# A fused cross-attention and routed feed-forward kernel: start-up reordered, last two feed-forward blocks interleaved by token tile

## What was changed

The loads of the first x and context are issued ahead of those of the router rows. Their statistics, rounding and split run as a short iteration -3 ahead of most constants. Ring slots are set one by one, and batch b waits only for slot b. GpSimd makes the other constants, and VectorE prepares the router's difference, later. The loads of batch 1 are issued behind the stacks of batch 0. ScalarE begins with an exponential of a constant, whose result isn't used. At the end, the last two down products run tile by tile: both blocks for tile 0, then both for tile 1, and so on. The part left out below only turns four code pieces of ScalarE's iteration into functions and moves two of VectorE's.

```diff
@@ -384,8 +384,6 @@
         @block.sync
         def _(sp):
 
-            sp.dma_start(weighted[:, :], w_router[0].partition_broadcast(P)).then_inc(wr_loaded, 16)
-            sp.dma_start(wdiff[:, :], w_router[1].partition_broadcast(P)).then_inc(wr_loaded, 16)
 
             def load_inputs(b):
 
@@ -406,6 +404,8 @@
                 sp.dma_start(c_in[:, :], ctx_eh[b]).then_inc(c_loaded, 16)
 
             load_inputs(0)
+            sp.dma_start(weighted[:, :], w_router[0].partition_broadcast(P)).then_inc(wr_loaded, 16)
+            sp.dma_start(wdiff[:, :], w_router[1].partition_broadcast(P)).then_inc(wr_loaded, 16)
             for kind, block_of in ((0, wfc_block), (1, wpr_block)):
                 sp.dma_start(wst[kind][:, :], block_of(0)).then_inc(wst_loaded[kind], 16)
 
@@ -417,8 +417,9 @@
                         sp.wait_ge(a_filled, a_through(it - 1, 6, GH - 1))
                     wait(sp, k_hi_done, b + 1)
                     wait(sp, k_lo_done, b + 1)
-                    if isinstance(b, int) and b < RING:
-                        sp.wait_ge(v_const, 3)
+                    if b < RING:
+                        sp.wait_ge(k_init, b + 1)
+                        sp.wait_ge(q_init, b + 1)
                         sp.wait_ge(pad_a, 1)
                     for n, part in enumerate(K_PART):
                         sp.dma_start(kst[n:P:RPE, slot, :, :].bitcast(F32),
@@ -430,7 +431,9 @@
                                      qparts[:, part, :].bitcast(F32)).then_inc(q_stacked, 16)
                     sp.dma_start(qst[SPLIT:P:PLACES, slot, :, :].rearrange("p h (k n) -> p (h k) n", n=P).bitcast(F32),
                                  pad_row[0:RPE, 0:P].unsqueeze(1).to_broadcast([RPE, H * NCH // 2, P])).then_inc(q_stacked, 16)
-                if has(it + 4):
+                if it == -2:
+                    load_inputs(1)
+                if has(it + 4) and it > -3:
                     load_x(it + 4)
                 if has(it):
                     store_weights(it, 0)
@@ -559,19 +562,25 @@
 
         @block.gpsimd
         def _(pool):
+            pool.memset(neghalf[:, :], -0.5).then_inc(ident_ready, 1)
             pool.memset(ident[:, :], 0.0).then_inc(const_a, 1)
-            pool.memset(upper[:, :], 1.0).then_inc(const_a, 1)
-            pool.memset(ones[:, :], 1.0).then_inc(const_ready, 1)
-            pool.memset(neghalf[:, :], -0.5).then_inc(const_ready, 1)
-            pool.wait_ge(const_a, 2)
+            pool.wait_ge(const_a, 1)
             pool.affine_select(out=ident[:, :], in_=ident[:, :], compare_op=ALU.not_equal, fill=1.0, base=0,
-                               pattern=[[-1, P]], channel_multiplier=1).then_inc(const_ready, 1)
-            pool.affine_select(out=upper[:, :], in_=upper[:, :], compare_op=ALU.is_gt, fill=0.0, base=0,
-                               pattern=[[1, P]], channel_multiplier=-1).then_inc(const_ready, 1)
-            pool.memset(qst[:, :, :, :].bitcast(F32), 0.0).then_inc(v_const, 1)
-            pool.iota(ident_i[:, :], pattern=[[0, 1]], base=0, channel_multiplier=1).then_inc(const_ready, 1)
-            pool.iota(starts_i[:, :], pattern=[[P, NT]], base=0, channel_multiplier=0).then_inc(const_ready, 1)
-            pool.wait_ge(const_ready, 6)
+                               pattern=[[-1, P]], channel_multiplier=1).then_inc(ident_ready, 1)
+            pool.memset(qst[:, 0, :, :].bitcast(F32), 0.0).then_inc(q_init, 1)
+
+            def constants():
+                pool.memset(qst[:, 1, :, :].bitcast(F32), 0.0).then_inc(q_init, 1)
+                pool.memset(upper[:, :], 1.0).then_inc(const_a, 1)
+                pool.memset(ones[:, :], 1.0).then_inc(const_ready, 1)
+                pool.iota(ident_i[:, :], pattern=[[0, 1]], base=0, channel_multiplier=1).then_inc(const_ready, 1)
+                pool.iota(starts_i[:, :], pattern=[[P, NT]], base=0, channel_multiplier=0).then_inc(const_ready, 1)
+                pool.wait_ge(const_a, 2)
+                pool.affine_select(out=upper[:, :], in_=upper[:, :], compare_op=ALU.is_gt, fill=0.0, base=0,
+                                   pattern=[[1, P]], channel_multiplier=-1).then_inc(const_ready, 1)
+                pool.memset(qst[:, 2, :, :].bitcast(F32), 0.0).then_inc(q_init, 1)
+
+            pool.wait_ge(ident_ready, 2)
 
             def power(dst, var, tmp, have, mid, done, b):
                 pool.wait_ge(have, b + 1)
@@ -654,7 +663,10 @@
                         out=sorted_rows[:, :], out_offset=bass.IndirectOffsetOnAxis(ap=slot[:, 0:1], axis=0),
                         in_=row[:, last, :], in_offset=None).then_inc(scattered, 16)
 
-            iterations(step)
+            step(-3, 0)
+            constants()
+            for it in range(-2, NB + 1):
+                step(it, it % RING)
 
             pool.wait_ge(pad_done, 1)
             pool.indirect_dma_start(
@@ -674,6 +686,9 @@
 
         @block.scalar
         def _(sc):
+            sc.wait_ge(ident_ready, 1)
+            nc.scalar.activation(left_mark[:, :], neghalf[:, :], ACT.Exp)
+
             def exps(it, s):
 
                 b, q = quad(it, s)
@@ -689,6 +704,12 @@
 
             def step(it, r):
                 b = it + 3
+                if b == 0:
+                    key_parts(it, b)
+                    next_values(it, r, b)
+                    queries(it, b)
+                    query_parts(it, b)
+                    return
                 for s in range(NQ):
                     if s == 0 and has(it - 1):
                         o_evac(it - 1, 1)
...
+            def next_values(it, r, b):
+
+                sc.wait_ge(a_filled, a_through(it, 5, MORE))
+
+                wait(sc, v_half[1], b - RING + 1)
+                nc.scalar.activation(vt_next[:, r, :], a_slot(it, 5, MORE)[0][:, :], ACT.Copy).then_inc(a_read, 1)
+
+            def queries(it, b):
+
+                sc.wait_ge(bias1_done, b + 1)
+                sc.wait_ge(x_loaded, 16 * (b + 1))
+                wait(sc, q_lo_done, b)
+                nc.scalar.activation(qf[:, :], x_in[:, :], ACT.Identity, bias=bias1[:, 0:1],
+                                     scale=rstd1[:, 0:1]).then_inc(q_done, 1)
+
+            def key_parts(it, b):
+
+                sc.wait_ge(c_loaded, 16 * (b + 1))
+                wait(sc, k_stacked, 16 * SPLIT * b)
+                nc.scalar.activation(kparts[:, HI, :], c_in[:, :], ACT.Copy).then_inc(k_hi_done, 1)
+
+            def query_parts(it, b):
+                sc.wait_ge(q_done, b + 1)
+                wait(sc, q_stacked, 16 * (SPLIT + 1) * b)
+                nc.scalar.activation(qparts[:, HI, :], qf[:, :], ACT.Copy).then_inc(q_hi_done, 1)
 
@@ -827,7 +859,8 @@
 
         @block.tensor
         def _(pe):
-            pe.wait_ge(const_ready, 6)
+            pe.wait_ge(ident_ready, 2)
+            pe.wait_ge(v_const, 1)
 
             def transposed(src, dst, done):
                 for k in range(NCH):
@@ -1006,22 +1039,28 @@
 
             def down_block(n):
 
+                for t in range(PER):
+                    down_tile(n, t)
+
+            def down_tile(n, t):
+
                 q, u = n // HB + 1, UNITS + n
-                rest_ready(pe, u)
-                pe.wait_ge(down_loaded[n % STREAM], 16 * (n // STREAM + 1))
+                if t == 0:
+                    rest_ready(pe, u)
+                    pe.wait_ge(down_loaded[n % STREAM], 16 * (n // STREAM + 1))
                 weights = down_blocks(w_buf[0])
-                for t in range(PER):
-                    tile = tile_of(q, t)
-                    if n % HB == 0:
-                        pe.wait_ge(y_done, tile - len(y_bank) + 1)
-                    for a, w in ((HI, HI), (HI, LO), (LO, HI)):
-                        last = nc.tensor.matmul(y_bank[tile % len(y_bank)][:, :],
-                                                act_t[:, u % ACTS, a, t * P:(t + 1) * P], weights[:, n % STREAM, w, :],
-                                                start=(n % HB == 0 and (a, w) == (HI, HI)),
-                                                stop=(n % HB == HB - 1 and (a, w) == (LO, HI)))
-                    if n % HB == HB - 1 and t < PER - 1:
-                        last.then_inc(y_psum, 1)
-                last.then_inc(g2_done, 1)
+                tile = tile_of(q, t)
+                if n % HB == 0:
+                    pe.wait_ge(y_done, tile - len(y_bank) + 1)
+                for a, w in ((HI, HI), (HI, LO), (LO, HI)):
+                    last = nc.tensor.matmul(y_bank[tile % len(y_bank)][:, :],
+                                            act_t[:, u % ACTS, a, t * P:(t + 1) * P], weights[:, n % STREAM, w, :],
+                                            start=(n % HB == 0 and (a, w) == (HI, HI)),
+                                            stop=(n % HB == HB - 1 and (a, w) == (LO, HI)))
+                if n % HB == HB - 1 and t < PER - 1:
+                    last.then_inc(y_psum, 1)
+                if t == PER - 1:
+                    last.then_inc(g2_done, 1)
 
```

(70 more changed lines are left out.)

## The computation

```python
def _L0_xattn_ref(q, k, v):                  # q = layernorm(x), k = v = ctx
    b, d, m = q.shape                        # 32, 128, 512
    qh = q.reshape(b * 8, d // 8, m)
    kh = k.reshape(b * 8, d // 8, -1)
    vh = v.reshape(b * 8, d // 8, -1)
    qk = jnp.einsum('bdm,bdn->bmn', qh, kh) / jnp.sqrt(d // 8)
    sm = jax.nn.softmax(qk, axis=-1)
    return jnp.einsum('bmn,bcn->bcm', sm, vh).reshape(b, d, m)

def _L0_ffn_ref(x, w_router, w_fc, w_proj):  # x = layernorm(x + attention)
    probs = jax.nn.softmax(x_flat @ w_router.T, axis=-1)
    top_idx = jnp.argmax(probs, axis=-1)
    top_weight = jnp.take_along_axis(probs, top_idx[:, None], axis=1)[:, 0]
    h = jnp.einsum('nd,ehd->enh', x_flat, w_fc)          # 2 experts, 2048 hidden
    a = jnp.square(jnp.where(h >= 0, h, 0.5 * h))
    expert_out = jnp.einsum('enh,edh->end', a, w_proj)
    mask = (top_idx[None, :] == jnp.arange(2)[:, None]).astype(x.dtype)
    return jnp.einsum('end,en->nd', expert_out, mask * top_weight[None, :])

x = x + _L0_xattn_ref(_layernorm(x), ctx, ctx)
x = x + _L0_ffn_ref(_layernorm(x), w_router, w_fc, w_proj)
```

## Where the time went without the edit

| what | value |
|---|---|
| time of three runs | 1668.32, 1670.69, 1671.23 us |
| the profiled execution | 1670.23 us, span 1668.5 us |
| busy: TensorE, VectorE, ScalarE, GpSimd | 1546.0, 1019.2, 960.1, 409.0 us |
| issue of the router rows' loads, of the first x and context loads | 0.80 and 1.27, 1.73 and 2.43 us |
| memsets of the whole rings: qst (GpSimd), kst (VectorE) | 1.89 to 7.10, 2.69 to 7.87 us |
| router's three operations on VectorE | 8.34 to 9.11 us |
| last block's activation complete (VectorE) | 1651.46 us |
| last two down products (TensorE), 12 matmuls each | begin at 1650.68 and 1653.48, end at 1656.45 us |

### Profiler output for the unedited kernel

How to read it: one execution, slowest core, us unless ns; L and a number is a source line. 1 busy time by engine, 2 the same in 40 slices (tenths; PEclk the granted TensorE clock), 3 DMA queues, 4 the chain that set the end, 5 groups by cost and what they waited for, 6 DMA issues and landing times. The chain is left out here.

```text
span 1668.5 us, 25126 instructions
## 1 busy us (share of the span) xinstructions
PE 1546.0 (93%) x8340; PEld 934.3 (56%) x8340; DVE 1019.2 (61%) x1885; ACT 960.1 (58%) x1815; POOL 409.0 (25%) x751
## 2 busy tenths in 40 slices
PE   4999999999999999999967999999999999999997
PEld 2433333333333333333326877888888888888885
DVE  6899999999999999999823233333332323333322
ACT  1688888888888888888752233333333333333332
POOL 4244444444444444445230001010000101010100
PEclk9999999999999999999998999999999999999999
DMA  4445545456565565564326757676676676666640
GB/s 146 136 136 186 166 162 181 154 180 199 161 213 181 171 211 174 193 209 155 118 82 233 292 203 278 206 213 211 181 236 188 205 213 207 209 212 182 212 139 26
DMA packets 156942, 306.92 MB, mean 184 GB/s; under 512 B 12240, under 2 KB 49104, under 8 KB 156048
## 3 DMA queue, kind: packets, MB, share of 16 engines
q1 hardware_dynamic: 151536, 288.21, 54.0%
q0 software_dynamic: 5280, 17.11, 2.6%
HBM read 202.18 MB, written 50.92 MB: 152 GB/s over the span
## 5 line engine op out<-in xcount | busy, mean ns | idle before, releaser
L1085 DVE TENSOR_REDUCE maxes<-v_bank 128x1 f32<-128x512 f32 x1024 | 646.9, 679 | 55.3 <-PE v_bank L847 52.9
L687 ACT ACTIVATE probs<-a_bank 128x512 f32<-128x512 f32 x1024 | 549.7, 611 | 124.3 <-PE a_bank L860 123.0
L847 PE MATMUL v_bank<-kst,qst 64*128 64x512 f32 x1024 | 406.7, 478 | 17.6 <-DMA qst<-pad_row 14.1
L860 PE MATMUL a_bank<-qst,kst 64*128 64x512 f32 x1024 | 397.4, 464 | 9.6 <-ACT probs L687 9.3
L860 PEld LDWEIGHTS a_bank<-qst,kst 64*128 64x128 f32 x1024 | 169.8, 185 | 311.5 <-ACT probs L687 236.8
L874 PE MATMUL o_bank<-probs,vt 128*32 128x512 f32 x2048 | 273.6, 605 | 51.3 <-ACT o_sb L754 50.8
L782 ACT ACTIVATE half_h<-v_bank 128x512 f32<-128x512 f32 x132 | 78.9, 598 | 382.1 <-PE v_bank L1002 334.2
L1244 DVE TENSOR_TENSOR leaky<-v_bank,half_h 128x512 f32<-128x512 f32 x132 | 91.3, 692 | 337.2 <-ACT half_h L782 337.1
L1018 PE MATMUL a_bank<-w_buf,act_t 128*128 128x512 f32 x864 | 223.6, 397 | 0.0
L667 POOL DMA_INDIRECT out<-rows_in x33 | 34.7, 1051 | 751.2 <-DVE rows_in L1268 746.1
L1002 PE MATMUL v_bank<-f_even,w_buf 128*128 128x512 f32 x768 | 189.4, 396 | 0.0
(11 more groups left out here) (117 smaller groups left out, 1481.2 us busy)
## 6 DMA issues: line engine op xcount, KB each, us to landing
w_buf<-up_t SPq DMA_DIRECT2D x120, 512.0 KB, 4.3
w_buf<-down_t SPq DMA_DIRECT2D x120, 512.0 KB, 4.4
kst<-kparts SPq DMA_DIRECT2D x96, 256.0 KB, 5.0
qst<-qparts SPq DMA_DIRECT2D x96, 256.0 KB
up_t<-w_parts SPq DMA_DIRECT2D x32, 512.0 KB, 2.9
down_t<-w_parts SPq DMA_DIRECT2D x32, 512.0 KB, 4.5
w_buf<-up_t SPq DMA_DIRECT2D x6, 2048.0 KB, 11.5
w_buf<-down_t SPq DMA_DIRECT2D x6, 2048.0 KB, 10.4
```

What stands on the lines that cost most here:

```text
L687: nc.scalar.activation(probs[:, q % 4, j, :], a_slot(it, s, j)[0][:, :], ACT.Exp, scale=SCALE).then_inc(a_read, 1)
L847: nc.tensor.matmul(bank[:, :], qst[top:top + HALF, slot, hp, c * P:(c + 1) * P], kst[top:top + HALF, slot, hp, :], start=True, stop=True). ...
L860: nc.tensor.matmul(bank[:, :], kst[top:top + HALF, slot, hp, c * P:(c + 1) * P], qst[top:top + HALF, slot, hp, :], start=True, stop=True). ...
L1085: nc.vector.reduce_max(maxes[:, score_slot(r, s), n:n + 1], v_slot(it, s, j)[0][:, :], AX.X).then_inc(v_read, 1)
```

## Timing with the edit

Run time went down by 0.52%.

The kernel with the change takes 1660.73 us (median of 5 executions, 1659.78 to 1663.82), the kernel before 1670.13 us (5 executions); the ratio is 0.9948, with a 95% interval of 0.9934 to 0.9963. The range given was 1661.5 to 1668.3 us, so it was faster, as forecast, and by more than the range allowed. The profiled execution took 1660.73 us, with a span of 1659.0 us.

What follows compares the result with a forecast made beforehand. The prediction took nothing to be saturated at the start and VectorE to bind from the first reduce; 1670.7 less 4.3 us (head) and 1.4 us (tail) gave 1665.0 us, lowered to 1664.6 us, range 1661.5 to 1668.3.

Steps and rivals of the forecast that it cites:

- What bounds, and that a head start survives: Start to attention part: nothing saturated until the reduces begin at 23.34 us; then VectorE works 10.00 of 10 us, carrying an earlier start through.
- The expected alternative: Second batch's late loads and GpSimd's constants open a gap, or the pipeline takes the gain back: 1672 us; chance of slower 0.03.
- the second batch's statistics: Start: they stand ahead of the first reduce and may hold it until about 18 us, a loss of 0.5 us.
- The landing of the first x: Start: issued about 0.9 us earlier, x lands near 5.4 us and is taken at once, a gain of 3.8 us.
- this possibility: Start: x may land earlier without the broadcasts ahead of it, so the forecast leans from 1665.0 to 1664.6 us.
- The DMAs that stack the first batch's keys: Start: kst's issue goes from 15.00 to about 9.3 us, 5.7 us in all.
- the start's net gain: Head: 5.7 us from earlier stacking, less 0.5 and less 0.9 us, gives 4.3 us.
- from the stack to TensorE's first scores: Start: the reduces were to follow kst's issue 8.3 us behind, as before.
- The router's three operations inside the full stretch: Attention part: these operations now fall among the reduces of VectorE's saturated stretch, a loss of 0.9 us.
- The end, with the last two down products done tile by tile: Tail: last store starts 0.8 instead of 2.56 us after its sum, less 0.4 us lost on TensorE: 1.4 us gained.

## Review

### Why the forecast had the sign right and the size too small

**The main cause of the outcome.** The first batch's chain from its load to the first score reduce is shorter by 7.2 us (23.34 to 16.14 us), and the attention part, in which VectorE is the busiest engine (9.97 of 10 us from 30 to 40 us, 94% from 200 to 400 us), hands the gain on: the exponentials lead by 6.3 us at the first (50.15 to 43.85 us) and at the last (862.4 to 856.1 us). With the end put back as it was, the kernel still was 5.6 to 6.0 us faster than before at equal granted clock. The parts of the new start need each other. The load order alone, in the old kernel, changed nothing (1670.11 against 1670.12 us), as x then lay from 3.94 to 9.20 us behind the memsets and constants. In the changed kernel, the same order was worth 1.85 us at the higher granted clock and 3.5 at the lower (three executions of each kernel there), and setting the rings slot by slot 4.2 and 4.7 us. What the early exponential and rounding the keys first give was not measured alone.

**What bounds, and that a head start survives: right.** The forecast said that no engine is saturated at the start and that VectorE, full from the first reduce on, carries a lead through. The lead was 6.3 us at the first exponential and 6.3 at the last, 812 us later. That VectorE is full all along was read from one stretch of 10 us; from 200 to 400 us it was busy 94% of the time and TensorE 92%, and the lead lasted all the same. The expected alternative, that the steady pipeline takes it back at the first exponentials, or that late loads of the second batch open a gap, did not happen. The first reduce waited for the second batch's statistics, by 0.5 us as forecast: it followed TensorE's first scores by 1.32 us instead of 0.80.

**The landing of the first x: the step that failed.** The forecast took the old flight of 4.6 us from issue to landing and moved only the issue, so x should land near 5.4 us and its statistics start 3.8 us earlier. They started at 3.84 us, 5.36 earlier. The flight, counted to these statistics, was 3.0 us once nothing stood ahead of the load; with the two broadcast loads put back ahead of it, it was 4.3 us, x was taken at 6.06 us, and the first reduce came 2.3 us later. So 1.3 us of the 1.6 between the two flights are what stood ahead in the queue; the other 0.3 stay open. By the Trainium skill, page "DMA: Bandwidth & Descriptors", section "Queues, rings and completion order", each DMA engine works through its ring's descriptors in order. The trace agrees in so far as the load landed later with others queued ahead of it, 4.3 against 3.0 us. The forecast named this possibility and allowed 0.4 us for it, against 1.6 measured. The DMAs that stack the first batch's keys were expected at 9.3 us and went out at 7.53, and the start's net gain came to 6.3 us instead of 4.3. Of these 2.0 us the landing gave 1.6; the steps from the statistics to the stack gave 0.2, and from the stack to TensorE's first scores 0.25 (7.29 instead of 7.54 us), which the forecast had left as it was.

**The router's three operations inside the full stretch: right.** Forecast 0.9 us of loss, as they now stand among the reduces; these pause for them from 28.57 to 29.39 us, and the lead falls from 7.2 us at the first reduce to 6.3 at the first exponential.

**The end, with the last two down products done tile by tile: right.** Forecast 1.4 us, from the last store following its sum by 0.8 instead of 2.56 us, less 0.4 us of waiting on TensorE. Measured: 0.80 us, a wait of 0.41 us ahead of a weight load, and 1.55 us in all. The last sum ended only 0.21 us later after the start of the second last down product (6.77 instead of 6.56 us), so half of the wait cost nothing, which is why the gain is 1.55 and not 1.4 us. Done alone in the old kernel it gave 1.5 to 1.9 us at equal clock. Tile by tile, sums come 1.4 us apart, and a store that takes 1.29 us keeps up with them.

**Two levels of TensorE's clock: missed.** The forecast subtracted from 1670.7 us as if it were one level. Executions of the old kernel take 1668.42 us at a mean granted clock of 0.992 (14 of 36) or 1670.77 us at 0.990 to 0.991 (22 of 36). In the profiled ones of the second kind, the clock falls from 2.4 to 1.2 GHz for 3.4 us (near 986 us in the old kernel), in a stretch of 10 us in which TensorE waited about 2 us for rows to be normalised; others had the same wait and kept the clock. From the first activation of the feed-forward part to its first sum the three profiled executions with this stretch took 116.8 to 117.0 us (the old kernel, and the new start or the new end alone), and the five without it 115.5 to 115.6 us, the old kernel with only the load order changed among them: 1.3 us are the clock's and not the change's. The two kinds of executions lie 2.4 us apart in the old kernel and 2.1 in the changed one; where the rest arises is not shown. The changed kernel takes 1660.49 us (7 of 10) or 1662.58 us (3 of 10), so at equal clock the change is worth 7.9 to 8.2 us, which agrees with the two leads in the traces, 6.3 + 1.55 = 7.9. The start alone and the end alone add up to 7.1 to 7.9 us. The difference of the medians, 9.4 us, is larger because most executions of the changed kernel had the higher clock and most of the old one the lower; in the two profiles the 1.3 us of that stretch stand between them. By the Trainium skill, page "TensorE: Matmul & The Clock Gate", section "What's actually happening", how much of a kernel's start runs at the lower clock differs between runs of the same kernel. Here it is a stretch in the middle of the kernel that some executions have and others lack, and both kinds were seen for each of seven kernels. Whether the change also makes the higher level likelier was not settled: it came in 7 of 10 executions against 14 of 36, and in 16 of 25 for all kernels with both the new start and the new end against 20 of 63 for the others, which looks like more than chance; but with the new start alone it was 1 of 6 and with the new end alone 2 of 11, so neither part is shown to bring it. Without the clock's share the time would have been near 1662.2 us (1670.13 less 7.9), and with the landing as forecast near 1662.3 us (1660.73 plus 1.6). Both lie inside the range of 1661.5 to 1668.3 us, so the miss of the range needed both errors.

### What to carry to other kernels

At the start of a kernel follow the first input from its issue to the first instruction of the saturated engine, and take out everything that stands ahead of it on any of its engines and queues; one such thing moved alone may bring nothing, as the next one then binds. When a load moves to the head of a queue, count the time of what it no longer waits behind as well as its earlier issue. Before subtracting from a median, look whether executions come at two levels, and compare at the same one.

### What was not expected of the hardware

The busy row of a memset on VectorE is shorter than what the memset occupies. One of 6144 values a partition shows 5.18 us busy with 1.23 us of idle ahead that nothing released, 6.41 us together; one of 2048 values shows 1.76 and 0.38 us, 2.14 together. Both sums are 1.04 ns a value (6.41/6144 and 2.14/2048), while the busy times alone give 0.84 and 0.86. This matters for an estimate: when the changed kernel was given back one memset for the whole ring, the end of that memset was expected at 10.3 us, with its busy row alone counted, and came at 11.20, and the kernel lost 4.2 us instead of 3.5. By the Trainium skill, page "VectorE: DVE Perf Modes", section "Zero memsets can be issued as uint32 (trn2)", a memset takes one cycle for each element; the sum of busy and idle time grows in that way, 3.0 times for 3 times the elements.

The same wait of some 2 us on TensorE was followed by 3.4 us at the lower clock in some executions and by none in others, at a cost of 1.3 us between the same two instructions (116.8 to 117.0 us from the first feed-forward activation to the first sum in three profiled executions, 115.5 to 115.6 in five). What decides between the two is not shown.
